# SyncE's order of transfers in an attention kernel: large transfers moved or held until the rows of maxima have landed

## The chip, the cores and the metric

One core of a Trainium2 chip runs the whole program. The metric is the device time of one execution in microseconds. The kernel before took 3002.06 us (median of 3 runs, 3001.97 to 3004.32); the profiled execution took 2997.17 us.

## The reference

```python
x = x + attn(layernorm(x), ctx)      # x: 16 x 512 x 512; 16 heads of 32; ctx as keys and values
#   q = ln(x) wq.T + bq;  k = ctx wk.T + bk;  v = ctx wv.T + bv
#   softmax(where(mask == 0, -1e9, q k.T / sqrt(32))) v, then wo.T + bo
x = x + experts(layernorm(x))        # 8 experts, each takes its 1024 best tokens of 8192
#   y = (silu(xg w1.T) * (xg w3.T)) w2.T, weighted by a softmax over the 1024, added to x
```

## The kernel before, in words

Attention comes first, then the experts; the change is in `attention` alone. A batch (16 of them) is cut into 8 **units**: unit u works on the four heads of group u // 2 and on one half (256) of the queries, and the code is unrolled over all 128 units. Every engine has its own program, written out by hand, and meets the others at semaphores. Each engine works strictly in its own order, so whatever stands behind a waiting instruction waits too.

**One unit on TensorE** (`body` of `tensor`). The softmax needs the maximum of every score row before the exponentials, so the scores are made twice. `scores_max` (L485) makes the scores of the *next* unit in eight pieces, pair 0 to 3 by query tile 0 and 1, and VectorE's `maximum` (L849) reduces each one; a piece of pair p waits for VectorE to have read the piece of pair p - 1. `maxima` (L502) transposes the 4 x 256 maxima. ScalarE copies a high part (`maxima_hi`, L694), VectorE makes the low part (`maxima_lo`, L853), and ScalarE issues two DMAs of 4 KB (`stack_max`, L687) that put these two **rows of maxima** under the stacked queries `qs`. They raise `mx_rows`. `scores_exp` (L495) of the unit then gives scores with the maximum already subtracted, in 4 key tiles by 2 pairs of heads; the first of them waits for `mx_rows`, and each for ScalarE to have emptied its half of the bank (`exp_done`). `exponentials` (L664) takes the exponential, GpSimd adds the key tiles up in three steps (`add_up`, L996), `probs_v` (L515) and `sums` (L523) make values and denominators, and VectorE divides (`normalise`, L860 and L862). Between these pieces TensorE does **jobs** in two places of a unit ("a" and "b", with small ones beside them): the projections of this and the next batch, the transposes of normalised tokens, the output projection `o` of the batch before. The table `JOBS` fixes them:

```python
JOBS = [
    {"a": ("v", 2), "b": ("v", 3)},
    {"a": ("k", 3), "b": ("q", 3)},
    {"a": ("o", 0), "b": ("o", 1), "bs": ("lt", 0)},
    {"a": ("o", 2), "b": ("o", 3), "as": ("lt", 1), "bs": ("lt", 2)},
    {"a": ("k", 0), "b": ("q", 0), "as": ("lt", 3), "bs": ("rt", 0)},
    {"a": ("k", 1), "b": ("q", 1), "as": ("rt", 1), "bs": ("rs", 0)},
    {"a": ("k", 2), "b": ("q", 2), "as": ("rt", 2), "bs": ("rt", 3)},
    {"a": ("v", 0), "b": ("v", 1), "as": ("rs", 1)},
]
```

**SyncE** issues every other transfer, in order, in one queue. `stack` (even units) copies the q and k parts of the next group from DRAM into `qs` and `ks`: six DMAs of 256 KB. `spill_k` and `spill_q` write a group's parts to DRAM (512 KB each). `stack_row` makes three 4 KB copies of the mask row, `load_x` and `load_residual` read 1 MB each (tokens of the next batch into `tok`, the residual into `tok2`), `load_ctx` 256 KB a tile, `load_keep` the mask (256 KB), `store_x2` writes the attention output, `store_xn` the normalised sum (1 MB), `store_router` the router's scores (two DMAs of 4 KB).

**The residual.** GpSimd's `residual_bias` (L983) adds the output bias to the four tiles of `tok2` after the load; VectorE adds a tile to the job `o` of the same number (L823, from `fill("a", "k", "o")` or at the start of the next unit) and raises `x2_done`; `statistics2` (L838) and `moments2` (L844) take mean and variance of the sum, GpSimd's `inverse_sigma` makes 1 / sigma, ScalarE's `normed2` applies it. `statistics` (L867) does the same for `tok`. GpSimd's `ctx_rest` (L963) makes the low part of the context; the key projection of the next batch (unit 4) waits for all four tiles. `k_rest` (L979) makes the low part of k, and `spill_k` waits for it.

Of the kernel before, what the change touches and what calls it, by code (L numbers as in the profile page):

```python
# [35 lines left out]
def attention(nc, x, ctxT, mask, wT, bq, bk, bv, bo, wgT, out, xn_dram, router_dram, q_parts, k_parts):  # L36
# [6 lines left out]
    B, S, D = x.shape  # L43
    H, DK = 16, 32
    CT = D // P
    KT = S // P
    HG = P // DK
    NG = H // HG
# [13 lines left out]
    with ExitStack() as ctx:  # L62
# [206 lines left out]
        def _(sp):  # L269
# [6 lines left out]
            def load_x(b):  # L276
                sp.dma_start(tok[:, :, :], x[bass.ds(b, 1)].rearrange("o (t p) d -> p (o t) d", p=P)).then_inc(x_in, 16)
# [5 lines left out]
            def load_ctx(b, t):  # L283
                sp.dma_start(ctx_f[:, t % 2, :], rows(ctxT, b, t)).then_inc(ctx_in[t % 2], 16)

            def load_residual(b):
                sp.dma_start(tok2[:, :, :], x[bass.ds(b, 1)].rearrange("o (t p) d -> p (o t) d", p=P)).then_inc(xres_in, 16)

            def spill_q(g, t):
                sp.wait_ge(q_hi_done, g + 1)  # L290
                sp.wait_ge(q_lo_done, g + 1)
                sp.dma_start(q_parts[t], q_st[:, :, :].bitcast(F32)).then_inc(q_spill, 16)

            def spill_k(g, t):
                sp.wait_ge(k_hi_done, g + 1)
                sp.wait_ge(k_lo_done, g + 1)
                sp.dma_start(k_parts[t], k_st[:, :, :].bitcast(F32)).then_inc(k_spill, 16)
# [11 lines left out]
            def stack_row(b, par):  # L309
                sp.wait_ge(row_done, 2 * b + par + 1)  # L310
                for h in range(1, HG):
                    sp.dma_start(ks[ROWS_MASK:ROWS_MAX, par, h, :].bitcast(F32), ks[ROWS_MASK:ROWS_MAX, par, 0, :].bitcast(F32)).then_inc(row_stack, 16)

            def store_x2(b, t):
                sp.wait_ge(x2_done, KT * b + t + 1)
                sp.dma_start(rows(out, b, t), tok2[:, t, :]).then_inc(x2_out[t // 2], 16)
# [31 lines left out]
            for t in (1, 2):  # L348
                spill_k(t, t)
                spill_q(t, t)  # L350

            def body(b, first, last):
                for u in range(UNITS):
                    unit = UNITS * b + u
                    if u in (5, 6, 7) and not last:
                        spill_k(NG * (b + 1) + u - 5, u - 5)
                    if u % 2 == 0 and not (last and u == 6):
                        stack(NG * b + u // 2 + 1, (u // 2 + 1) % NG)
                    if u == 0:
                        stack_row(b, 1)  # L360
                        if not last:


                            sp.wait_ge(xT_lo_done, KT * (b + 1))
                            load_x(b + 1)
                            load_ctx(b + 1, 0)
                            load_ctx(b + 1, 1)
                    if u == 2:
                        if not last:
                            for t in range(2, CT):  # L370
                                sp.wait_ge(ctx_lo_done, CT * (b + 1) + t - 1)
                                load_ctx(b + 1, t)
                        spill_k(NG * b + 3, 3)
                        spill_q(NG * b + 3, 3)
                    if u == 3 and not first:
                        store_x2(b - 1, 0)
                        store_x2(b - 1, 1)
                    if u == 4 and not first:
                        store_x2(b - 1, 2)
                        store_x2(b - 1, 3)  # L380
                    if u in (5, 6, 7) and not last:
                        spill_q(NG * (b + 1) + u - 5, u - 5)
                    if u == 6:
                        if not last:
                            stack_row(b + 1, 0)
                    if u == 7:
                        if not first:

                            sp.wait_ge(xn2_out, 16 * b)
                            sp.wait_ge(xnT_done, KT * b)  # L390
                        load_residual(b)
                        if not first:
                            store_router(b - 1, 1)
                    if u == 2 and not last:
                        load_keep(b + 1)
                    if u == 6 and not first:
                        store_xn(b - 1)
                        store_router(b - 1, 0)
                    if u == 7 and not first:
                        sp.wait_ge(rscore_out, 32 * RS * b)  # L400
                        sp.sem_inc(rscore_seen, 1)

            over_batches(sp, B, body)

# [400 lines left out]
        def _(dve):  # L805
# [87 lines left out]
            def body(b, first, last):  # L893
                table = jobs_of(first, last)
                for u in range(UNITS):
                    unit = UNITS * b + u
                    has_next = not (last and u == UNITS - 1)
                    has_prev = not (first and u == 0)

                    def fill(place, *kinds):  # L900
                        if place in table[u] and table[u][place][0] in kinds:
                            kind, t, n = table[u][place]
                            read(b, kind, t, ps_job[BANK[place]], job_base(b) + n + 1)

                    if has_next:
                        maximum(unit + 1, 0)

                    if u > 0 and "b" in table[u - 1] and table[u - 1]["b"][0] in "qo":
                        kind, t, n = table[u - 1]["b"]
                        read(b, kind, t, ps_job[1], job_base(b) + n + 1)  # L910
                    if u == 1 and not last:
                        statistics(b + 1, (2,))
                    if has_next:
                        maximum(unit + 1, 1)
                    fill("as", "lt", "rs")
                    if u == 1 and not last:
                        statistics(b + 1, (3,))
                    if u in (3, 4) and not first:
                        statistics2(b, 2 * u - 5)
                    if has_next:  # L920
                        maximum(unit + 1, 2)
                    if u == 1 and not last:
                        moments(b + 1)
                    if u == 4 and not first:
                        moments2(b)
                    if has_next:
                        maximum(unit + 1, 3)
                    fill("a", "k", "o")
                    if has_next:
                        maxima_lo(unit + 1)  # L930
                    if has_prev:
                        normalise(unit - 1, (u - 1) % UNITS)
                    fill("bs", "lt", "rs")
                    if u in (2, 3) and not first:
                        statistics2(b, 2 * u - 4)
                    if u == 0 and not last:
                        statistics(b + 1, (0, 1))
# [13 lines left out]
        def _(pool):  # L951
# [72 lines left out]
            def body(b, first, last):  # L1024
                table = jobs_of(first, last)
                for u in range(UNITS):
                    unit = UNITS * b + u
                    if not (first and u == 0):
                        add_up(unit - 1, 2)
                    for w in OUTPUTS[u]:  # L1030
                        if not (first and w < 0):
                            output_lo(UNITS * b + w, w % UNITS)
                    if u == 0 and not first:
                        for t in range(1, KT):
                            residual_bias(b - 1, t)
                    if u == 1 and not last:
                        inverse_sigma(0, mv1, KT * (b + 2), rstd1, 4 * (b + 1))
                    if u == 4 and not first:
                        inverse_sigma(1, mv2, KT * b, rstd2, 4 * (b - 1))
                    if u == 3 and not last:  # L1040
                        keep_from_mask(b + 1)
                        ctx_rest(b + 1, 2)
                        ctx_rest(b + 1, 3)
                    add_up(unit, 0)
                    if "a" in table[u] and table[u]["a"][0] == "k":
                        k_rest(group(b, table[u]["a"][1]))
                    if u == 1 and not last:
                        ctx_rest(b + 1, 0)
                        ctx_rest(b + 1, 1)
                    add_up(unit, 1)  # L1050
                    if u == UNITS - 1:
                        residual_bias(b, 0)

            over_batches(pool, B, body)
# [722 lines left out]
```

## Time and profile before

| what | value |
|---|---|
| median of 3 runs | 3002.06 us |
| the profiled execution | 2997.17 us; its span from first to last instruction 2995.2 us |
| set-up and first batch | 0 to 172.05 us |
| batches 1 to 14, which repeat | 172.05 to 1660.76 us, 106.3 us a batch |
| last batch and end of attention | 1660.76 to about 1787 us |
| experts | from there to the end |

In the rows below a timeline row gives start and duration in us, engine, line, operation, out<-in, shapes, how many were merged, and in brackets the idle time of the engine just before it and what ended that. SPq and ACTq are DMA issues. PEld is TensorE's weight load, which runs beside PE. A unit starts with its first L495; in batch 8, from which most rows come, units 0 to 4 start at 916.03, 929.18, 941.82, 955.06 and 968.72 us.

### The profile page before, as it was taken

The page shows a single profiled execution, that of the slowest core. Times are in us where ns is not written, and L with a number is a line of the kernel's source. Part 1 is how long each engine was busy: PE and PEld are TensorE (multiplying, and loading weights), DVE is VectorE, ACT ScalarE, POOL GpSimd, SP SyncE. Part 2 cuts the span into 40 slices and gives each one's busy share as a digit, 9 for nine tenths or more (in the row PEclk, how much of TensorE's full clock was granted, in tenths as well). Part 3 has the DMA queues.
Part 4 walks back from the last instruction along what each step waited for, and adds up shares of the span by engine and source line. Part 5 has one row for each costly group of instructions (what it writes and reads, how often), then busy time and mean ns, then how long its engine had stood idle before and what let it go on. Part 6 is the DMA issues. An engine that isn't in the chain of part 4 may idle for free. (4 is left out here: it accounts for less than half of the span.)

```text
span 2995.2 us, 47479 instructions
## 1 busy us (share of the span) xinstructions
PE 2803.3 (94%) x17985; PEld 2175.1 (73%) x17985; DVE 1805.2 (60%) x2818; ACT 1299.6 (43%) x2202; POOL 1519.3 (51%) x1004
## 2 busy tenths in 40 slices
PE   5999999999999999999999961899999999999998
PEld 3677777777777777777777741688888888788887
DVE  4777777777777777777777748534344353535331
ACT  3555656565565566566556531222223232222221
POOL 2787787788778778778777742111111111111111
PEclk8999999999999999999999985899999999999999
DMA  5355555546545564554655421132333241323321
GB/s 176 111 152 164 157 142 157 158 133 174 164 124 158 152 174 130 168 151 125 172 164 145 122 93 56 57 84 65 89 73 84 56 112 37 103 56 84 86 37 18
DMA packets 147817, 349.02 MB, mean 117 GB/s; under 512 B 16496, under 2 KB 18032, under 8 KB 141488
## 3 DMA queue, kind: packets, MB, share of 16 engines
q1 hardware_dynamic: 131248, 311.93, 35.6%
q0 software_dynamic: 14336, 33.56, 6.3%
q8 instruction: 117, 1.92, 0.3%
q10 hardware_dynamic: 2048, 1.05, 0.1%
q14 instruction: 68, 0.56, 0.1%
HBM read 227.33 MB, written 117.70 MB: 115 GB/s over the span
## 5 line engine op out<-in xcount | busy, mean ns | idle before, releaser
L664 ACT ACTIVATE probs<-ps_exp 128x512 f32<-128x512 f32 x1024 | 610.5, 598 | 439.0 <-PE ps_exp L495 427.1
L849 DVE TENSOR_REDUCE mx<-ps_max 128x1 f32<-128x512 f32 x1024 | 670.3, 685 | 169.4 <-PE ps_max L485 164.0
L996 POOL TENSOR_TENSOR psumk<-psumk,probs 128x1024 f32<-128x1024 f32 x256 | 613.1, 2395 | 27.9 <-ACT probs L664 2.2
L1694 POOL DMA_INDIRECT out<-y,idx_out x64 | 102.8, 1606 | 920.8 <-DVE y L1590 710.3
L996 POOL TENSOR_TENSOR psumk<-probs 128x1024 f32<-128x1024 f32 x128 | 304.8, 2381 | 338.6 <-PE ps_av L523 312.4
L495 PEld LDWEIGHTS ps_exp<-qs,ks 100*128 100x128 f32 x2048 | 366.6, 190 | 144.2 <-DMA qs<-rows 48.7
L495 PE MATMUL ps_exp<-qs,ks 100*128 100x256 f32 x2048 | 434.5, 295 | 30.0 <-DMA qs<-rows 27.8
L485 PE MATMUL ps_max<-ks,qs 98*128 98x512 f32 x1024 | 398.8, 410 | 16.1 <-DVE mx L849 11.3
L1448 PE MATMUL ps_h<-exT_hi,ew_hi 128*128 128x512 f32 x1024 | 402.2, 393 | 1.5 <-DVE exT_lo L1566 1.5
L1448 PE MATMUL ps_h<-exT_lo,ew_hi 128*128 128x512 f32 x1024 | 399.6, 390 | 0.0
L1448 PE MATMUL ps_h<-exT_hi,ew_lo 128*128 128x512 f32 x1024 | 399.1, 390 | 0.0
L860 DVE RECIPROCAL at_f<-ps_av 128x256 f32<-128x256 f32 x128 | 225.0, 1758 | 123.5 <-PE ps_av L523 123.5
L1524 ACT ACTIVATE silu<-ps_h 128x512 f32<-128x512 f32 x128 | 76.3, 596 | 460.8 <-PE ps_h L1448 460.8
L515 PE MATMUL ps_av<-probs,v 128*32 128x256 f32 x4096 | 271.8, 383 | 1.0 <-ACT probs L664 1.0
L1574 DVE TENSOR_TENSOR g_f<-ps_h,silu 128x512 f32<-128x512 f32 x128 | 88.3, 690 | 291.8 <-ACT silu L1524 291.8
L485 PEld LDWEIGHTS ps_max<-ks,qs 98*128 98x128 f32 x1024 | 184.9, 189 | 55.6 <-DVE mx L849 31.6
L1448 PEld LDWEIGHTS ps_h<-exT_hi,ew_hi 128*128 128x128 f32 x1024 | 192.7, 188 | 41.5 <-issue 1.9
L1448 PEld LDWEIGHTS ps_h<-exT_hi,ew_lo 128*128 128x128 f32 x1024 | 192.8, 188 | 40.4
L1448 PEld LDWEIGHTS ps_h<-exT_lo,ew_hi 128*128 128x128 f32 x1024 | 192.8, 188 | 39.0
L1466 PE MATMUL ps_y<-ew_hi,g_hi 128*128 128x512 f32 x512 | 204.7, 400 | 0.0
L515 PEld LDWEIGHTS ps_av<-probs,v 128*32 128x32 f32 x4096 | 120.1, 110 | 113.7 <-issue 46.3
L1466 PE MATMUL ps_y<-ew_hi,g_lo 128*128 128x512 f32 x512 | 200.0, 391 | 0.0
(206 smaller groups left out, 4918.2 us busy)
## 6 DMA issues: line engine op xcount, KB each, us to landing
qs<-q_parts SPq DMA_DIRECT2D x192, 256.0 KB, 4.6
ks<-k_parts SPq DMA_DIRECT2D x192, 256.0 KB, 6.7
w_stage<-in_weights SPq DMA_DIRECT2D x48, 1024.0 KB, 5.0
tok<-in_x SPq DMA_DIRECT2D x32, 1024.0 KB, 6.8
k_parts<-k_st SPq DMA_DIRECT2D x64, 512.0 KB, 3.0
q_parts<-q_st SPq DMA_DIRECT2D x64, 512.0 KB, 6.0
ctx_f<-in_ctx SPq DMA_DIRECT2D x64, 256.0 KB, 7.4
out<-tok SPq DMA_DIRECT2D x64, 256.0 KB, 4.3
```

The source lines that it names most:

```text
L485: nc.tensor.matmul(ps_max[:, qt, :], qs[0:ROWS_MAX, par, pair, q], ks[0:ROWS_MAX, par, pair, :], start=True, stop=True).then_inc(sc_max, 1)
L495: last = nc.tensor.matmul(ps_exp[:, h, :], ks[0:ROWS, par, h, kt * P:(kt + 1) * P], qs[0:ROWS, par, h, q0:q0 + QW], start=True, stop=True)
L515: last = nc.tensor.matmul(av[h * DK:(h + 1) * DK, 0, :], v[:, kt, (g * HG + h) * DK:(g * HG + h + 1) * DK], probs[:, kt, h, :], start=(kt ...
L664: nc.scalar.activation(probs[:, kt, h, :], ps_exp[:, h, :], ACT.Exp, scale=SCALE).then_inc(exp_done, 1)
L849: nc.vector.tensor_reduce(out=mx[:, qt, pair:pair + 1], in_=ps_max[:, qt, :], axis=AX_X, op=ALU.max).then_inc(max_done, 1)
L860: nc.vector.reciprocal(at_f[:, u % 2, :], ps_av[u % 2][:, 1, :]).then_inc(recip_done, 1)
L996: nc.gpsimd.tensor_tensor(out=psumk[:, :, :], in0=probs[:, 0] if step == 0 else psumk[:, :, :], in1=probs[:, step + 1], op=ALU.add).then_i ...
L1448: last = nc.tensor.matmul(ps_h[ht % 2][j][:, :], l[:, c, f], r[:, c, :], start=(c == 0 and i == 0), stop=(c == CT - 1 and i == 2))
L1466: last = nc.tensor.matmul(ps_y[t % 2][:, :], l[:, ht, s], r[:, f, :], start=(ht == 0 and i == 0), stop=(ht == HT - 1 and i == 2))
L1524: nc.scalar.activation(silu[:, ht % 2, :], ps_h[ht % 2][0][:, :], ACT.Silu).then_inc(silu_done, 1)
L1574: nc.vector.tensor_tensor(out=g_f[:, ht % 2, :], in0=ps_h[ht % 2][1][:, :], in1=silu[:, ht % 2, :], op=ALU.mult).then_inc(g_f_done, 1)
L1694: pool.indirect_dma_start(out=out, out_offset=bass.IndirectOffsetOnAxis(ap=idx_out[:, i:i + 1], axis=0), in_=y[:, i % HTT, :], in_offset=N ...
```

## The change

SyncE gets a wait of its own, `rows_landed(unit)`: it holds until the rows of maxima of unit + 1 have landed. Behind it now stand the context tiles (units 0 and 2), the mask, the residual's load (unit 0 of the next batch instead of unit 7), and the stores of router scores and normalised tokens (unit 6). `load_x` goes to unit 5 for the batch after next, the spills of k go one unit up in the order, the mask row's copies stand before the spill of k in unit 6. GpSimd's `residual_bias` goes from units 7 and 0 to unit 2. VectorE's `statistics2` of tile 1 goes behind the four maxima in unit 3, that of tile 3 behind the third in unit 4, `moments2` behind the fourth.

```diff
@@ sync, body
+            def rows_landed(unit):
+                sp.wait_ge(mx_rows, MX_ROWS * (unit + 2))
-                    if u in (5, 6, 7) and not last:
-                        spill_k(NG * (b + 1) + u - 5, u - 5)
                     if u % 2 == 0 and not (last and u == 6):
                         stack(NG * b + u // 2 + 1, (u // 2 + 1) % NG)
                     if u == 0:
                         stack_row(b, 1)
+                        if first:
+                            sp.wait_ge(xT_lo_done, KT)
+                            load_x(1)
+                        rows_landed(unit)
                         if not last:
-                            sp.wait_ge(xT_lo_done, KT * (b + 1))
-                            load_x(b + 1)
                             load_ctx(b + 1, 0)
                             load_ctx(b + 1, 1)
+                        if not first:
+                            load_residual(b - 1)
+                    if u == 1:
+                        spill_k(NG * b + 3, 3)
                     if u == 2:
+                        spill_q(NG * b + 3, 3)
+                        rows_landed(unit)
                         if not last:
                             for t in range(2, CT):
                                 sp.wait_ge(ctx_lo_done, CT * (b + 1) + t - 1)
                                 load_ctx(b + 1, t)
-                        spill_k(NG * b + 3, 3)
-                        spill_q(NG * b + 3, 3)
+                            load_keep(b + 1)
...
+                    if u == 5 and b + 2 < B:
+                        sp.wait_ge(xT_lo_done, KT * (b + 2))
+                        load_x(b + 2)
                     if u in (5, 6, 7) and not last:
                         spill_q(NG * (b + 1) + u - 5, u - 5)
+                    if u == 6 and not last:
+                        stack_row(b + 1, 0)
+                    if u in (4, 5, 6) and not last:
+                        spill_k(NG * (b + 1) + u - 4, u - 4)
                     if u == 6:
-                        if not last:
-                            stack_row(b + 1, 0)
+                        rows_landed(unit)
+                        if not first:
+                            store_router(b - 1, 0)
+                            store_xn(b - 1)
                     if u == 7:
                         if not first:
+                            store_router(b - 1, 1)
+                            sp.wait_ge(rscore_out, 32 * RS * b)
+                            sp.sem_inc(rscore_seen, 1)
                             sp.wait_ge(xn2_out, 16 * b)
                             sp.wait_ge(xnT_done, KT * b)
-                        load_residual(b)
...
+                        if last:
+                            load_residual(b)
@@ vector, body
-                    if u in (3, 4) and not first:
-                        statistics2(b, 2 * u - 5)
                     if has_next:
                         maximum(unit + 1, 2)
                     if u == 1 and not last:
                         moments(b + 1)
                     if u == 4 and not first:
-                        moments2(b)
+                        statistics2(b, 3)
                     if has_next:
                         maximum(unit + 1, 3)
+                    if u == 4 and not first:
+                        moments2(b)
                     fill("a", "k", "o")
+                    if u == 3 and not first:
+                        statistics2(b, 1)
                     if has_next:
                         maxima_lo(unit + 1)
@@ gpsimd, body (add_up(unit - 1, 2) and output_lo stand before the first of these)
-                    if u == 0 and not first:
-                        for t in range(1, KT):
-                            residual_bias(b - 1, t)
+                    if u == 2 and not first:
+                        residual_bias(b - 1, 0)
+                        residual_bias(b - 1, 1)
...
                     add_up(unit, 0)
+                    if u == 2 and not first:
+                        residual_bias(b - 1, 2)
...
                     add_up(unit, 1)
-                    if u == UNITS - 1:
+                    if u == 2 and not first:
+                        residual_bias(b - 1, 3)
+                    if last and u == UNITS - 1:
                         residual_bias(b, 0)
```

## Rows read from the trace of the kernel before

**Rows 1.** Busy time by stretch, units 0 and 4 of batch 8; last: PEclk, DMA share, GB/s.
```profile
916.03:929.18 13.15, 12.25 (x92) 9.00 (x90) 8.48 (x13) 7.84 (x15) 13.01 (x9) 1.00 0.90 242
...
968.72:982.34 13.62, 13.36 (x99) 9.93 (x98) 10.68 (x21) 8.79 (x17) 10.36 (x10) 1.00 0.63 156
```

**Rows 2.** Waits of PE, then PEld, batches 1 to 14: total us, times, longest us.
```profile
PE ps_exp L495 <- DMA qs<-rows: 26.4, 39, 1.4
PE ps_max L485 <- DVE mx L849: 7.5, 28, 0.3
...
PEld ps_exp L495 <- DMA qs<-rows: 44.5, 42, 1.8
...
PEld ps_max L485 <- DVE mx L849: 21.2, 34, 0.7
```

**Rows 3.** Timeline of ACT: the first unit of all, then batch 8, units 0, 2 and 3.
```profile
69.78 1.81 ACTq L687 DMA_DIRECT2D qs<-rows  x2
...
923.88 1.20 ACTq L687 DMA_DIRECT2D qs<-rows  x2
...
949.73 1.20 ACTq L687 DMA_DIRECT2D qs<-rows  x2
950.97 0.81 ACT L668 ACTIVATE tok<-tok,shift,rstd 128x512 f32<-128x512 f32 x1 [1.28 <-DVE rows L853]
952.90 0.60 ACT L639 ACTIVATE xT_hi<-ps_job 128x512 fp32r<-128x512 f32 x1 [1.11 <-PE ps_job L466]
953.40 1.28 ACT L664 ACTIVATE probs<-ps_exp 128x512 f32<-128x512 f32 x2
...
959.11 0.63 ACT L651 ACTIVATE ctx_hi<-ctx_f 128x512 fp32r<-128x512 f32 x1
```

**Rows 4.** Timeline of PE: starts of the first unit, of units 1 and 3; L485 in unit 3.
```profile
72.74 0.79 PE L495 MATMUL ps_exp<-qs,ks 100*128 100x256 f32 x2 [0.55 <-DMA qs<-rows]
...
929.18 0.50 PE L495 MATMUL ps_exp<-qs,ks 100*128 100x256 f32 x2 [0.90 <-DMA qs<-rows]
...
955.06 0.50 PE L495 MATMUL ps_exp<-qs,ks 100*128 100x256 f32 x2 [0.56 <-DMA qs<-rows]
...
960.71 0.50 PE L485 MATMUL ps_max<-ks,qs 98*128 98x512 f32 x1 [0.26 <-DVE mx L849]
```

**Rows 5.** Timeline of DVE, batch 8: end of unit 0, units 2, 3 and 7.
```profile
928.51 1.29 DVE L867 BATCH_NORM_STATS2 stats<-tok 128x6 f32<-128x512 f32 x2 [1.08 <-DMA tok<-in_x]
...
948.22 0.68 DVE L823 TENSOR_TENSOR tok<-ps_job,tok 128x512 f32<-128x512 f32 x1
949.73 0.41 DVE L853 TENSOR_TENSOR rows<-ps_max,rows 4x256 fp32r<-4x256 f32 x1 [0.82 <-ACT rows L694]
...
959.38 0.68 DVE L838 BATCH_NORM_STATS2 stats<-tok 128x6 f32<-128x512 f32 x1
...
1012.99 0.60 DVE L829 COPY rows<-ps_job 8x128 f32<-8x128 f32 x2 [0.29 <-PE ps_job L456]
```

**Rows 6.** Timeline of POOL, batch 8, units 1 to 3, and the end of attention.
```profile
941.35 1.31 POOL L979 TENSOR_TENSOR k_st<-k_st 128x512 fp32r<-128x512 f32 x1
...
945.10 4.96 POOL L996 TENSOR_TENSOR psumk<-psumk,probs 128x1024 f32<-128x1024 f32 x2
...
961.19 2.54 POOL L963 TENSOR_TENSOR ctx_lo<-ctx_f,ctx_hi 128x512 fp32r<-128x512 f32 x2
...
1751.38 1.26 POOL L983 TENSOR_TENSOR tok<-tok,bo_row 128x512 f32<-128x512 f32 x1
```

**Rows 7.** Timeline of SP, batch 8: the spill of k at the start of unit 7.
```profile
1009.12 0.35 SPq L297 DMA_DIRECT2D k_parts<-k_st  x1
```

**Rows 8.** The page, DMA issues: how many, KB each, median us from issue to landing.
```profile
ctx_f<-in_ctx SPq DMA_DIRECT2D x64, 256.0 KB, 7.4
...
normed<-tok SPq DMA_DIRECT2D x16, 1024.0 KB, 8.8
k_st<-in_mask SPq DMA_DIRECT2D x16, 256.0 KB, 3.3
```

More of the change, by code:

```diff
@@ L380, in body @@
                         store_x2(b - 1, 3)
+                    if u == 5 and b + 2 < B:
+                        sp.wait_ge(xT_lo_done, KT * (b + 2))
+                        load_x(b + 2)
                     if u in (5, 6, 7) and not last:
                         spill_q(NG * (b + 1) + u - 5, u - 5)
+                    if u == 6 and not last:
+                        stack_row(b + 1, 0)
+                    if u in (4, 5, 6) and not last:
+                        spill_k(NG * (b + 1) + u - 4, u - 4)
                     if u == 6:
-                        if not last:
-                            stack_row(b + 1, 0)
+                        rows_landed(unit)
+                        if not first:
+                            store_router(b - 1, 0)
+                            store_xn(b - 1)
                     if u == 7:
                         if not first:
+                            store_router(b - 1, 1)
+                            sp.wait_ge(rscore_out, 32 * RS * b)
+                            sp.sem_inc(rscore_seen, 1)
                             sp.wait_ge(xn2_out, 16 * b)
                             sp.wait_ge(xnT_done, KT * b)
-                        load_residual(b)
[L392 to L401, printed above, removed]
+                        if last:
+                            load_residual(b)
             over_batches(sp, B, body)
```

## The prediction

> **What bounds the kernel now.** I read the busy time by stretch first, unit by unit. In unit 0 of batch 8 TensorE is busy for 12.25 of 13.15 us, in unit 4 for 13.36 of 13.62, and the granted clock is 1.00, the upper of its two levels (2.4 GHz), in both [rows 1]. A batch lasts as long as TensorE's stream of instructions, so all that can be won is its idle time. The waits of TensorE over batches 1 to 14 then show that there are only two kinds [rows 2]. The first exponent matmul of a unit waits for a DMA into `qs` 39 times (26.4 us), and a score piece waits for a maximum of VectorE 28 times (7.5 us). A matmul's idle counts from the modelled end of the one before, so 26.4 and 7.5 are low; the weight load's entries, 44.5 and 21.2, hold idle that the matmuls cover, so they are high. I take 33 and 12, nearer to the matmuls: 45 us in all, 3.2 a batch.
>
> The timelines say where. 39 waits in 14 batches are about three a batch: at the start of unit 1 (0.90 in batch 8), of unit 3 (0.56), and of unit 7. What is late is the second row of maxima. ScalarE issues two in 1.20 us, the second some 0.6 before that row's end. In the first unit of all the second leaves at about 71.0 [rows 3] and its matmul starts at 72.74 [rows 4]: 1.7 us. In unit 0 of batch 8 it leaves at 924.5 and the matmul starts at 929.18, in unit 2 at 950.35 and 955.06: 4.7 us each. The DMA engines' share is 0.90 (242 GB/s) in unit 0; in unit 4 it is 0.63 [rows 1], and the unit behind that does not wait. So the rows of maxima are late where SyncE has much queued.
>
> A rule speaks against this reading. The Trainium skill, page "DMA: Bandwidth & Descriptors", section "Queues, rings and completion order", states that each DMA engine goes round-robin between the issuers' rings, packet by packet; by it a 4 KB transfer on ScalarE's own ring would hardly queue behind SyncE's, and holding SyncE's back would gain nothing. The trace does not agree (1.7 against 4.7 us).
>
> **The change part by part.** SyncE issues the same transfers; it gains three waits a batch, and what stands behind each is late on purpose.
>
> *Unit 0 to 1.* The 1 MB token load is gone and two context tiles are held; `stack` and the mask copies stay in front. The rows leave at 924.5 and land 1.7 later, or up to 4.7 if the stack still drains. Without its wait of 1.07 (0.90 and the covered 0.17) unit 1 would start at 928.1, so 3.6 us suffice, and I take the whole wait as gone. Behind SyncE's wait stand the context (wanted at the end of unit 1) and the residual (wanted in unit 2, over 20 us later): nothing lost. VectorE's 1.08 us wait for tokens [rows 5] goes too, but unit 1 starts as much earlier, so its first maximum stays as late against TensorE; 0 to 0.3 lost, I take 0.1.
>
> *Unit 6 to 7.* The 1 MB store of normalised tokens is held, and I take this wait as gone too. The first router scores now leave behind the spill of k, which GpSimd's part of k sets and which left at 1009.12 [rows 7]. Two issues later that is about 1010.1, landing 1.7 to 4.7 later, at 1011.8 to 1014.8. VectorE needs their buffer at 1012.99 [rows 5], about 0.75 earlier with the wait gone. It has some slack; 0 to 1.5 a batch, I take 0.2, near the quiet end, for only one spill is in front.
>
> *Unit 2, the residual.* This is where I expect the price. GpSimd comes to unit 2 with k's rest from 941.35, two context rests and two additions that end at 945.10 + 4.96 = 950.06 [rows 6]. The first `residual_bias`, 1.26 us long, now stands behind them and ends at 951.3. VectorE's sum of `o` 0 waits for it and stands ahead of `maxima_lo`: it moves from 948.22 to 951.4, and `maxima_lo` from 949.73 to 952.0, past the 0.82 us that it used to idle [rows 5]. The second row leaves at 952.5 instead of 950.35. ScalarE waits to issue it, and behind that issue stand a normalisation (0.81), a transposed copy (0.60) and two exponentials (1.28) [rows 3]. One after the other from 953.1, starts 0.5 to 0.7 apart, the first exponential ends at 954.95; unit 3's first exponent matmul needs its bank. The row itself lands at 954.2 if quiet. Without waiting unit 3 would start at 955.06 - 0.73 = 954.3. So about 0.6 is lost where 0.73 was: holding transfers wins nothing here. Bounds: nothing lost, or 2.9, if the row takes the loaded 4.7 us and lands at 957.2. The spill of k also stands ahead of this unit's stack now and makes it some 1.5 us later; I cost that at nothing, since unit 3 starts late anyway, and at most at 0.8.
>
> *Units 3 and 4, VectorE.* `statistics2` at 959.38 [rows 5] stood ahead of the third pair and cost the 0.26 (0.43 with the covered part) of 960.71 [rows 4]; unit 4 has the same. Behind the maxima it fits into the wait for ScalarE's copy in unit 3; in unit 4 the fourth pair slips by 0.6, which is covered by the matmuls before the transposes. Both waits go. But `normalise` of unit 2 starts 1.4 later, so the first maximum in unit 3 does too, and the second pair waits about 0.3 a batch.
>
> *GpSimd's load.* The four bias additions (5.0 us) now lie in its fullest stretch, while units 7 and 0, where they stood, had idle time. `ctx_rest`, which ended at 961.19 + 2.54 = 963.73 [rows 6], ends 4.0 later. TensorE's first k projection wants it at about 968.8 in unit 4: covered by 1.1 us, no cost; past that every microsecond is one of TensorE's.
>
> *The held context.* Its last two tiles leave when unit 3 starts, near 955. ScalarE splits the first at 959.11 [rows 3]. 256 KB took 7.4 us in the crowded queue and 3.3 for the mask, which had little in front [rows 8]. I take 3.3: no wait.
>
> *Ends.* The last batch's residual now waits for a 1 MB store (8.8 us median [rows 8]) that used to go a unit earlier. 0 to 8.8; I take 0, since GpSimd wants it at 1751.38, 10 us after the last unit began [rows 6].
>
> **Sum.** 45 gained; 14 x (0.1 + 0.2 + 0.6 + 0.3) = 17 given back; 28 net. The profiled execution took 2997.2, so 2969; the median of the runs is 4.9 us (0.16%) higher, so 2974 against it. 0.2% (6 us) is about what a measurement of this kernel can tell from no change.
>
> **The rivals.** *All of it is won*: GpSimd's late sum costs TensorE nothing, because ScalarE or VectorE catch up. For it: I summed the chain from starts that overlap a little; against: ScalarE has no idle left in it after the issue. 3002 - 45 = 2957. *The rows stay late*: round-robin rules and the cause is another (by the Trainium skill's rule above); then only VectorE's 12 less 8 given back is left: 2998. *The late sum costs more*: the row is late and also slow, or the stack is: 1.8, halfway to the bound, instead of 0.6, 14 x 1.2 = 17 more, 2991. *Slower*: the held context tiles take the 7.4 us of the crowded queue. They land at 962.4; ScalarE stands 3.3 at its split in unit 3, its exponentials behind it, and TensorE loses all but the half microsecond that it has in hand, 2.8 a batch, 39 us: 3013. The point from which it decides is a landing later than 6.6 us after issue, where the loss passes the 2.0 a batch won elsewhere. Against it: in front of them the queue has drained, since the rows of maxima have landed.
>
> **How the numbers follow.** My forecast has 0.62, all won 0.14, late and slow 0.11, rows still late 0.07, slower 0.06. Only the last is slower by over 0.2% and only the fourth within it; a little of the third goes there as well. The range runs from the full gain to the dearer late sum, with 3 us of room at either end: 2954 to 2994.
>
> **What would show it.** Right: TensorE's waits for DMA into `qs` fall from 39 to under 15, all at the start of unit 3; VectorE idles about 3 us before the sum of `o` in unit 2, ended by GpSimd; no score piece waits at the third pair in units 3 and 4; DMA share below 0.8 in unit 0. Wrong: waits at units 1 and 7 of the old length (the rule above), ScalarE idle before its context split, or TensorE waiting for `ctx_lo` in unit 4.

## The result and the profile after

| | before | after |
|---|---|---|
| median of 4 runs | 3002.01 us | 2967.55 us (2965.54 to 2969.42) |
| ratio | | 0.9885, 95% interval 0.9868 to 0.9903 |
| the profiled execution | 2997.17 us | 2966.71 us, span 2964.7 us |
| batches 1 to 14 | 1488.71 us | 1455.55 us |

The change takes 1.15% off; 2974 was forecast. The repeating batches give 33.2 us in the profiled pair and all else takes 2.7 back.

Waits of TensorE (PE) and of its weight load (PEld), batches 1 to 14 of the kernel after: total us, times, longest us.

```profile
PE ps_exp L507 <- ACT probs L676: 6.1, 10, 0.9
PE ps_exp L507 <- DMA qs<-rows: 2.1, 3, 1.1
...
PEld ps_exp L507 <- DMA qs<-rows: 12.6, 14, 1.6
...
PEld ps_max L497 <- DVE mx L861: 6.7, 25, 0.3
```

Against [rows 2], the 39 waits for a row of maxima are 3, and the 28 of a score piece for a maximum are gone from the matmuls. What is new is the first line: ten times TensorE stands for ScalarE's exponentials. These ten and the three are all at the start of unit 3. Of the 25 in the last line, 14 are in unit 1 and 11 in unit 3.

Busy time by stretch, kernel after: length, then PE, PEld, DVE, ACT, POOL (with counts), granted clock, DMA share, GB/s. First the 14 batches, then units 0, 1, 2 and 4 of batch 8, last unit 4 of the last batch.

```profile
172.18:1627.73 1455.55, 1444.72 (x10977) 1095.46 (x10976) 1096.58 (x1737) 877.17 (x1597) 1159.28 (x743) 1.00 0.56 155
899.97:912.07 12.10, 12.10 (x92) 9.20 (x91) 8.51 (x13) 7.03 (x14) 7.87 (x5) 1.00 0.66 151
912.07:924.61 12.54, 12.41 (x92) 9.31 (x91) 10.13 (x20) 7.63 (x15) 9.65 (x9) 1.00 0.33 111
924.61:937.92 13.31, 12.71 (x96) 9.48 (x94) 9.41 (x14) 8.08 (x15) 13.17 (x9) 1.00 0.75 198
...
951.30:964.30 13.00, 13.00 (x99) 9.97 (x98) 10.69 (x21) 8.78 (x17) 12.04 (x11) 1.00 0.67 164
...
1676.81:1690.01 13.20, 11.43 (x71) 6.21 (x70) 9.51 (x18) 7.47 (x15) 11.75 (x10) 0.74 0.64 161
```

Unit 0 was 13.15 us with TensorE busy for 12.25 [rows 1]; it is 12.10 now and busy throughout. Its DMA share fell from 0.90 to 0.66. Only unit 2 still has idle time to speak of, 0.60 us.

The table below is counted from the traces: from the first exponent matmul of a unit to that of the next, mean of batches 1 to 14, us. Its other columns are the runs that are told of further down.

| unit | before | after | early_bias | spill_order | stats_early | all_three | no_hold | x_back | stat_back | hold_before |
|---|---|---|---|---|---|---|---|---|---|---|
| 0 | 13.40 | 12.09 | 12.09 | 12.08 | 12.09 | 12.09 | 13.46 | 12.37 | 12.08 | 12.08 |
| 1 | 12.34 | 12.54 | 12.54 | 12.54 | 12.15 | 12.16 | 12.19 | 13.27 | 12.54 | 18.82 |
| 2 | 13.07 | 13.39 | 12.87 | 12.54 | 12.91 | 12.57 | 15.36 | 13.36 | 13.43 | 13.05 |
| 3 | 13.65 | 13.34 | 13.03 | 13.02 | 13.06 | 13.02 | 14.03 | 13.38 | 13.90 | 13.65 |
| 4 | 13.62 | 13.02 | 13.02 | 13.01 | 13.02 | 13.02 | 13.02 | 13.02 | 13.61 | 13.60 |
| 5 | 13.37 | 13.37 | 13.37 | 13.37 | 13.37 | 13.38 | 13.37 | 13.37 | 13.37 | 13.37 |
| 6 | 13.55 | 12.97 | 12.98 | 13.07 | 12.96 | 12.92 | 12.98 | 13.08 | 13.07 | 13.63 |
| 7 | 13.34 | 13.25 | 13.25 | 13.25 | 13.25 | 13.26 | 13.26 | 13.25 | 13.26 | 13.34 |
| batch | 106.34 | 103.97 | 103.14 | 102.89 | 102.80 | 102.40 | 107.68 | 105.10 | 105.27 | 111.55 |

Units 0, 3, 4 and 6 win; units 1 and 2 give back. Unit 2 got longer than before, and the timeline of its engines in batch 8 of the kernel after says why (start, duration, engine, line; in order of the chain).

```profile
927.92 4.93 POOL L1010 TENSOR_TENSOR psumk<-psumk,probs 128x1024 f32<-128x1024 f32 x2
...
932.81 2.51 POOL L997 TENSOR_TENSOR tok<-tok,bo_row 128x512 f32<-128x512 f32 x2
...
934.19 0.69 DVE L835 TENSOR_TENSOR tok<-ps_job,tok 128x512 f32<-128x512 f32 x1 [3.09 <-POOL tok L997]
934.91 0.41 DVE L865 TENSOR_TENSOR rows<-ps_max,rows 4x256 fp32r<-4x256 f32 x1
...
932.54 3.40 ACTq L699 DMA_DIRECT2D qs<-rows  x2
935.99 0.82 ACT L680 ACTIVATE tok<-tok,shift,rstd 128x512 f32<-128x512 f32 x1 [3.48 <-DVE rows L865]
936.71 0.58 ACT L651 ACTIVATE xT_hi<-ps_job 128x512 fp32r<-128x512 f32 x1
937.19 1.07 ACT L676 ACTIVATE probs<-ps_exp 128x512 f32<-128x512 f32 x2
...
937.92 0.47 PE L507 MATMUL ps_exp<-qs,ks 100*128 100x256 f32 x2 [0.60 <-ACT probs L676]
```

GpSimd's two additions end at 932.85, its first `residual_bias` about 934.1. VectorE idles 3.09 us for it, then writes the low half of the maxima. ScalarE, in order, stands 3.48 us at the issue of the second row; its normalisation, copy and exponentials come behind. Unit 3 starts when the first of these exponentials has ended, so unit 2 is long.

### The profile page after: what moved, and what is told of

It reads as the page before. It is cut to its first block and busy times, and to the rows that moved or that the text cites. A ratio compares the mean times of both kernels' runs of the same rounds, so it can differ in the third digit from the quotient of the medians.

```text
span 2964.7 us, 47510 instructions
## 1 busy us (share of the span) xinstructions
PE 2797.3 (94%) x17985; PEld 2184.4 (74%) x17985; DVE 1800.7 (61%) x2818; ACT 1293.4 (44%) x2202; POOL 1519.1 (51%) x1004
## 3 DMA queue, kind: packets, MB, share of 16 engines
q10 hardware_dynamic: 2048, 1.05, 0.1%
```

## The experiments

Each kernel is the kernel after with one edit, but for the last. Two sorts of numbers judge them: the table above, and the time from ScalarE's issue of the second row to the last of its completion events in the trace, called the row's landing time (median of 14 batches).

### no_hold: SyncE holds nothing

```diff
             def rows_landed(unit):
-                sp.wait_ge(mx_rows, MX_ROWS * (unit + 2))
+                return
```

> The changed kernel with rows_landed doing nothing: the order of SyncE's transfers stays, nothing is held. Theory (what is queued in front delays a 4 KB row of maxima): in unit 0 the context tiles and the residual (1.5 MB) go out right behind the stack, the second row takes over 4 us instead of 1.7 and unit 0 takes about 1.2 us longer (13.3 instead of 12.09); in unit 2 the context and the mask add 0.75 MB, 0.5 to 1 us; unit 6 stays as it is, because the spill of k in front of that wait leaves only when unit 7 starts and so holds the stores by itself. Together 1.7 to 2.2 us a batch, 24 to 31 us: 2991 to 2998. Rival (each DMA engine serves the issuers' rings in turn, so held transfers do not matter; the gain came from the order and from VectorE): no difference, 2967.

It takes 3026.25 us, ratio 1.0087 to the kernel before, 1.007 to 1.0104: slower than both kernels, and 28 us above the range expected. TensorE's waits for the rows in batches 1 to 14, then by stretch units 0, 2 and 3 of batch 8 and unit 3 of batch 10:

```profile
PE ps_exp L507 <- DMA qs<-rows: 52.0, 28, 3.4
```
```profile
931.37:944.47 13.10, 12.22 (x91) 8.99 (x89) 9.54 (x15) 7.82 (x15) 8.92 (x5) 1.00 0.89 242
956.65:971.29 14.64, 12.80 (x95) 9.50 (x94) 10.74 (x16) 8.42 (x15) 14.50 (x10) 1.00 0.88 249
971.29:984.34 13.05, 13.05 (x98) 10.10 (x99) 10.47 (x17) 7.80 (x15) 13.03 (x8) 1.00 0.07 26
...
1184.64:1199.27 14.63, 14.63 (x98) 11.29 (x99) 9.52 (x15) 7.83 (x15) 12.73 (x9) 0.88 0.06 20
```

The waits are back at units 1 and 3, 14 times each. Unit 0 loses 1.37 us, all that it had won, as expected. The row's landing time at unit 1 is 4.99 us; in the kernel after it is 1.69. Unit 6 loses nothing, also as expected: its stores stand behind a spill that GpSimd releases late, so that order alone holds them. Unit 2 loses 1.97, more than the 0.5 to 1 expected: there the row leaves late, by GpSimd's sum, and then takes 4.62 on top. Unit 3 loses 0.69, which was not expected. In eight of the 14 batches its granted clock is 0.80 to 0.88 in the mean, so part of it ran at the lower level (1.2 GHz), and it takes 14.57 to 15.91 us; TensorE had stood for 2.2 to 3.4 us at its start. In the six batches with a clock of 1.00 it takes 13.05 to 13.08, after stands of 1.8 to 2.9. Without the wait, the rest of the change is a loss of 0.9%. That the rows were late for a reason other than SyncE's queue falls with this run.

### x_back: the token load in unit 0 again

```diff
                     if u == 0:
                         stack_row(b, 1)
+                        if not first and not last:
+                            sp.wait_ge(xT_lo_done, KT * (b + 1))
+                            load_x(b + 1)
                         rows_landed(unit)
...
-                    if u == 5 and b + 2 < B:
-                        sp.wait_ge(xT_lo_done, KT * (b + 2))
-                        load_x(b + 2)
```

> The changed kernel with the 1 MB load of tokens back in unit 0, behind the mask copies and in front of the wait (it was moved to unit 5). Theory: with 1 MB behind the stack the queue drains near 12 us of unit 0, the second row of maxima takes 3 to 4.5 us instead of 1.7, and unit 0 takes 0.3 to 1.0 us longer; VectorE waits for the tokens again, under 1 us; 5 to 14 us in all, 2972 to 2981. Rival (round-robin): no difference in unit 0, 2967.

It takes 2982.28 us, ratio 0.9933 (0.9916 to 0.9949), just above what was expected. Batch 8, units 0 and 1, then VectorE's first statistics of the tokens in unit 1:

```profile
912.38:924.47 12.09, 12.09 (x92) 9.18 (x90) 7.81 (x11) 7.03 (x14) 7.88 (x5) 1.00 0.85 221
924.47:938.01 13.54, 12.63 (x92) 9.31 (x90) 10.92 (x21) 7.63 (x15) 9.64 (x9) 1.00 0.40 119
```
```profile
924.67 1.29 DVE L878 BATCH_NORM_STATS2 stats<-tok 128x6 f32<-128x512 f32 x2 [0.89 <-DMA tok<-in_x]
```

With 1 MB in front of the row and the context and residual behind, the landing time is 3.77 us, about what unit 1 can bear: unit 0 loses 0.28 in the mean. The larger price is in unit 1, 0.73: VectorE waits for the tokens with the maxima behind it. (It is 0.56 without batch 1, where the granted clock of that unit is 0.89.) So the move of the load to unit 5 pays mostly by having the tokens there in time, and the hold of the context by letting the rows through.

### hold_before: the hold of unit 0 alone, in the kernel before

```diff
+            def rows_landed(unit):
+                sp.wait_ge(mx_rows, MX_ROWS * (unit + 2))
...
                         if not last:
+                            rows_landed(unit)
                             sp.wait_ge(xT_lo_done, KT * (b + 1))
                             load_x(b + 1)
```

> The kernel before with only the wait of unit 0 added: the token load and the two context tiles go out when the rows of maxima of unit 1 have landed. Theory: unit 0 loses its wait (13.4 to 12.1 us), but the tokens, 1 MB sent 10.2 us into unit 0, land 4 to 6 us into unit 1, VectorE's statistics at the end of unit 0 wait for them ahead of all of unit 1's maxima, and unit 1 takes 4 to 5 us longer: 2.5 to 4 us a batch more in the sum, 3035 to 3060. So the hold pays only with the load moved to unit 5. Rival: VectorE catches up within unit 1 and the hold alone gains 1.3 us a batch: 2984.

It takes 3083.39 us, one run, beyond the range expected. Unit 0 is 12.08, as short as in the kernel after; unit 1 is 18.82. TensorE's and VectorE's waits from 172 to 1700 us, then unit 1 of batch 8 by stretch:

```profile
PE ps_max L490 <- DVE mx L854: 67.5, 42, 5.0
DVE stats L872 <- DMA tok<-in_x: 61.6, 14, 5.1
```
```profile
978.40:997.19 18.79, 14.44 (x91) 10.87 (x90) 11.11 (x21) 7.62 (x15) 10.22 (x10) 0.82 0.22 80
```

The held tokens land 4 to 5 us after VectorE wants them. The miss against 4 to 5 us a batch is in the last row: the granted clock of the stretch is 0.82, so part of it ran at the lower level, and TensorE was busy for 14.44 us with what took it 12.41 in the kernel after. The stall cost 2 us a second time. Another 12 us lie in the first batch, which is that much longer than in the kernel before. A hold is only worth something if what it holds is not wanted soon.

### stat_back: VectorE's order of before in units 3 and 4

```diff
+                    if u in (3, 4) and not first:
+                        statistics2(b, 2 * u - 5)
                     if has_next:
                         maximum(unit + 1, 2)
...
-                    if u == 4 and not first:
-                        statistics2(b, 3)
+                    if u == 4 and not first:
+                        moments2(b)
                     if has_next:
                         maximum(unit + 1, 3)
...
-                    if u == 3 and not first:
-                        statistics2(b, 1)
```

> The changed kernel with VectorE's order of before: statistics2 of tiles 1 and 3 ahead of the third pair of maxima in units 3 and 4, moments2 ahead of the fourth. Theory: the third pair holds up a score piece again, 0.4 to 0.9 us in unit 3 (VectorE comes late into it) and 0.45 to 0.6 in unit 4: 12 to 21 us, 2980 to 2988. Rival: VectorE's place matters only together with the late rows, so that with the rows early nothing or less than 0.2 us a unit comes back: 2967 to 2972.

It takes 2985.18 us, ratio 0.9943 (0.9926 to 0.996), within the expected range. TensorE's wait, batches 1 to 14, then unit 3 of batch 8:

```profile
PE ps_max L497 <- DVE mx L861: 7.4, 28, 0.3
```
```profile
949.21:963.18 13.97, 13.71 (x99) 10.05 (x99) 11.60 (x19) 8.20 (x16) 13.97 (x9) 1.00 0.28 96
```

The 28 waits of [rows 2] are back, and units 3 and 4 are 0.56 and 0.59 longer: VectorE's half of the change is worth some 17 us, although the wait's own line shows 7.4.

### early_bias: the first residual sum's GpSimd part earlier

GpSimd has idle time in unit 1, and the residual is there by then. If its late addition is what costs unit 2, doing it ahead of `add_up(unit, 0)` of unit 1 frees the row.

```diff
                     if u == 2 and not first:
-                        residual_bias(b - 1, 0)
                         residual_bias(b - 1, 1)
...
+                    if u == 1 and not first:
+                        residual_bias(b - 1, 0)
                     add_up(unit, 0)
```

> The changed kernel with one thing moved: GpSimd's first residual_bias of a batch goes from unit 2 (behind the addition that ends 8.2 us into it) to unit 1, into GpSimd's idle 2.3 us before its first addition there; the residual has landed by then. Theory: GpSimd's late bias is what delays VectorE's sum of o 0 (it idles 3.1 us before it), maxima_lo and the second row of maxima in unit 2, and the exponentials behind that issue. Then the idle goes, the second row leaves at about 8.5 us of unit 2 instead of 10.75, unit 2 takes about 12.5 instead of 13.3 us and unit 3 some 0.2 less: about 1.0 us a batch, 14 us, 2953. Rival: the rows are late in unit 2 anyway, since the spill of k stands ahead of the stack there and the queue holds 2.5 MB until past 12 us: the row then leaves at 8.5 but lands near 12.7, unit 2 takes 12.7 to 13.0, and only 4 to 9 us are won.

It takes 2957.4 us, ratio 0.9853 (0.9836 to 0.9869). The sum of `o` 0, the low half of the maxima and the issue of the row in unit 2 of batch 8, and that unit by stretch:

```profile
927.08 0.68 DVE L835 TENSOR_TENSOR tok<-ps_job,tok 128x512 f32<-128x512 f32 x1
...
928.61 0.41 DVE L865 TENSOR_TENSOR rows<-ps_max,rows 4x256 fp32r<-4x256 f32 x1 [0.85 <-ACT rows L706]
...
928.60 1.20 ACTq L699 DMA_DIRECT2D qs<-rows  x2
```
```profile
920.67:933.37 12.70, 12.70 (x95) 9.51 (x93) 9.94 (x15) 8.47 (x15) 12.56 (x8) 1.00 0.79 207
```

VectorE's idle time of 3.09 is gone and 10 us are won, 0.5 a batch in unit 2 and 0.3 in unit 3. But unit 2 ends at 12.87 and not at the 12.5 of the theory: the row leaves 2.2 us sooner and now takes 4.14 to land. Both had a part: GpSimd's sum was the later of two obstacles, and the rival's spill behind it the next.

### spill_order: early_bias, with the spill of k behind the stack and the spill of q behind the row

```diff
-                    if u == 1:
-                        spill_k(NG * b + 3, 3)
                     if u == 2:
-                        spill_q(NG * b + 3, 3)
+                        spill_k(NG * b + 3, 3)
                         rows_landed(unit)
...
                             load_keep(b + 1)
+                        spill_q(NG * b + 3, 3)
```

> early_bias with the spills of group 3 put elsewhere: the spill of k behind unit 2's stack instead of ahead of it, the spill of q behind the wait and the context and mask loads. Theory: in early_bias the second row of maxima in unit 2 takes 4.1 us because the spill of k, the stack and the spill of q (2.5 MB) are still draining; with only 2 MB in front, issued from the unit's start, it takes 1.7 to 2.5 us, and unit 2 goes from 12.87 to 12.5 us: 5 us in all, 2952. Rival: something else sets unit 2 (ScalarE's or GpSimd's chain): it stays at 12.9, 2957.

It takes 2949.14 us, ratio 0.9823 (0.9808 to 0.9838). Unit 2 of batch 8, by stretch:

```profile
916.64:929.16 12.52, 12.52 (x95) 9.63 (x94) 9.78 (x15) 8.32 (x15) 12.38 (x8) 1.00 0.72 185
```

The mean is 12.54, where 12.5 was expected, and the landing time falls from 4.14 to 1.83 us. The place of two 512 KB spills made the difference. The spill of q no longer leaves ahead of the row; the spill of k still does, but no longer holds up the stack, which leaves 1.6 us sooner in the unit than in the kernel after. The run doesn't tell the two moves apart. Of the 8 us between the medians of early_bias and this run, the 14 batches give 3.5 in the profiled pair, and 2.6 lie in the first batch, where the granted clock of early_bias was lower (0.96 against 0.98).

### stats_early and all_three: the 0.4 us of unit 1

The first has early_bias in it, the second spill_order too; both move VectorE's last two statistics of the next tokens from unit 1 to the end of unit 0, and the first two further forward in unit 0, where VectorE has idle time and the tokens, loaded since unit 5, are there.

```diff
-                    if u == 1 and not last:
+                    if u == 1 and first:
                         statistics(b + 1, (2,))
...
+                    if u == 0 and not first and not last:
+                        statistics(b + 1, (0, 1))
...
                     if u == 0 and not last:
-                        statistics(b + 1, (0, 1))
+                        statistics(b + 1, (0, 1) if first else (2, 3))
```

> early_bias with VectorE's statistics of the next batch's tokens moved, which the early load allows: tiles 0 and 1 behind unit 0's maxima, where VectorE waits for ScalarE's copy, tiles 2 and 3 at the end of unit 0, none in unit 1 (the first batch keeps its order). Theory: in unit 1 the two statistics stand between the pairs of maxima and cost TensorE 0.28 at the second pair; without them unit 1 goes from 12.54 to about 12.15 us: 5 us, 2952. Rival: what VectorE saves there comes back, because the statistics push maxima_lo of unit 0 and with it the rows: unit 0 0.2 to 0.4 longer, no gain.

It takes 2953.03 us, ratio 0.984 (0.9825 to 0.9855). Unit 1 falls to 12.15.

> The early first bias, the spills of group 3 behind the stack, and the early statistics together. If the three terms are independent: a batch of 103.14 - 0.37 - 0.39 = 102.4 us, 10 to 11 us less than early_bias: 2947. Rival: one of the moves makes the next thing late (GpSimd's context rests for the key projection of unit 4, or the rows in unit 0) and less than 5 us come of both.

It takes 2947.79 us, ratio 0.9819 (0.9805 to 0.9832). By stretch, the 14 batches and units 1 and 2 of batch 8 of all_three:

```profile
170.44:1604.00 1433.56, 1433.46 (x10978) 1093.36 (x10976) 1100.41 (x1737) 880.54 (x1597) 1159.73 (x743) 1.00 0.56 158
...
899.27:911.43 12.16, 12.16 (x91) 9.24 (x90) 9.22 (x18) 7.63 (x15) 10.92 (x10) 1.00 0.34 114
911.43:923.98 12.55, 12.55 (x95) 9.63 (x94) 9.78 (x15) 8.33 (x15) 12.41 (x8) 1.00 0.71 193
```

TensorE has no idle time left that the profile shows: 1433.46 of 1433.56 us. In the kernel after, the same work stood as 1444.72 us of busy time, so some 11 us of waits had been counted as busy there; the ends of matmuls are modelled. The gains add up unit by unit. This version beats both kernels. Against spill_order its batches are 0.49 us shorter, 6.9 us in 14; the medians differ by 1.35 only, less than the spread of the runs (2941.89 to 2948.14, and 2946.05 to 2950.07), so that last step is shown by the units, not by the totals.

## Why the prediction was right

The mechanism and the sign hold, the size within 7 us. A batch by the terms of the sum (forecast against measured, minus is a gain):

- *Rows of units 1 and 7*: 33 us over three waits, less the 0.73 of unit 3, is -1.63 a batch; units 0 and 6 measured -1.31 and -0.58. no_hold shows that unit 0's came from the hold; unit 6's came from the order of the queue and not from its wait. The forecast had not told the two apart.
- *VectorE in units 3 and 4*: 12 us in 14 batches (0.86 a batch) and 0.3 given back is -0.56; measured -0.31 and -0.60. This is the term of the gain that was mis-sized most. Without any wait both units take 13.02 (spill_order), so before they lost 0.63 and 0.60, 17 us in 14 batches: midway between the 12 taken and the weight loads' 21.2 [rows 2]. The 0.3 given back in unit 3 came as forecast (13.34 less 13.02), and early_bias shows it to hang on unit 2's late normalisation.
- *Unit 2*: won 0.73, lost 0.6, net -0.13; measured +0.32. Each link of the chain came out: VectorE's sum was to begin 9.6 us after the unit's start and did, the second row to leave at 10.7 and it left at 10.73 (932.54 + 3.40 - 0.6, less 924.61), and in batch 8 the first exponential, not the row, ended the wait at 13.31 where 13.13 was forecast. By spill_order's 12.54 the wait cost 0.85, and what it replaced was 0.53, not 0.73. The stack, 1.6 us later behind the spill of k, was priced at nothing, and here ScalarE ended ten of the waits and the row three; once GpSimd's sum is early, the stack and the spill of q cost 0.33 together (early_bias 12.87, spill_order 12.54).
- *Unit 1*: +0.1 forecast, +0.19 measured. stats_early shows that all of it, and 0.2 that was there before, were VectorE's statistics ahead of the maxima.
- *Router scores*: 0.2 forecast, nothing lost. VectorE does wait for their transfer, 11 times, 5.1 us in 14 batches, but has the slack; unit 7 is 0.09 shorter.
- *Held context*: 3.3 us from issue to landing forecast; 2.64 and 3.38 for the two in batch 8, and ScalarE does not wait. The rival on the slower side had no ground; where its mechanism is real is hold_before, with tokens in place of context.
- *GpSimd's context rest*: 4 us later and covered by 1.1 was forecast; it ends at 949.96 and unit 4 starts at 951.30, so it is covered by 1.3.
- *Ends*: 0 forecast. The residual of the last batch, which this term was about, came in time: GpSimd's addition begins 10.1 us into the last unit in both kernels. But the last batch is 1.45 longer, below, and 1.05 come behind the last unit's start, a stretch in which the ten traces differ by 1.4 among themselves.

The sum is -2.02 forecast, -2.37 measured. The terms miss by -0.26 (rows), -0.35 (VectorE), +0.45 (unit 2), +0.09 (unit 1) and -0.29 (router scores). These misses partly cancel, so that the sum comes this near is in part luck. The rival "all of it is won" gives 2957; that is what early_bias runs at, by undoing the very step that the forecast priced. The rule of the Trainium skill, page "DMA: Bandwidth & Descriptors", section "Queues, rings and completion order", that each DMA engine takes the issuers' rings in turn, packet by packet, would have left no_hold as fast as the kernel after; it is 59 us slower, so the traces do not agree with what the prediction drew from it.

## What to carry to other kernels

A small transfer that an engine waits for should not be issued behind bulk that nobody wants soon, even where the bulk stands in another engine's queue: hold the bulk until the small one has landed, but first move what is wanted soon out of the held part. The Trainium skill, page "DMA: Bandwidth & Descriptors", section "Rules for kernel authors", advises to issue a DMA early and to wait late; here that was right for the tokens (hold_before) and wrong for context, residual and spills (no_hold, spill_order). On an engine that works in order, an operation that waits for a slow neighbour goes behind those that others wait for, or its input is made earlier where the neighbour is idle.

## What was not expected of the hardware

The landing time of 4 KB on ScalarE's queue follows what SyncE has outstanding. At unit 1, with the same `stack` and mask copies in front, it was 1.69 us with nothing else, 3.77 with 1 MB (x_back), 4.99 with 1.5 MB (no_hold). The Trainium skill, page "DMA: Bandwidth & Descriptors", section "Queues, rings and completion order", also states that a semaphore's increment is an ordered write, which lands only after every earlier write of that DMA engine, across its queues. By that rule a row could wait for the bulk's writes even where the rings take turns.

The packets in the traces tell the row's data from its semaphore. SyncE's queue is q1 there and ScalarE's q10, and two rows are 16 packets. Below are the packets that start in unit 0 of batch 8 from the issue of the first row on: the first 3.9 us in no_hold, then the first 2.07 us in the kernel after (queue, packets, MB, share of the 16 DMA engines).

```profile
q1 hardware_dynamic: 715, 1.39, 103.0%
```
```profile
q1 hardware_dynamic: 25, 0.03, 6.2%
q10 hardware_dynamic: 16, 0.01, 1.4%
```

In no_hold 715 packets of SyncE start in that time and none of the rows'. In the median of the 14 batches the last packet of the rows' data starts 1.34 us after the second issue in the kernel after, 2.98 in x_back and 4.12 in no_hold; the last completion event follows 0.35, 0.79 and 0.87 us behind that. So of the 3.3 us that no_hold adds, 2.8 pass before the data starts, and the ordered write can have added some 0.5 at most. Why the turns of the rings did not let the rows in sooner is not shown.

A clock that falls is a second price on a stall. In hold_before it came with TensorE's waits of up to 5.0 us for VectorE, in no_hold behind its waits of 2.2 to 3.4 us for the rows, though not behind each of that length: what decides between them is not shown.

In the last batch of the kernel after, unit 2 is 12.73 us instead of 12.20, because its row lands 4.1 us after issue (in spill_order, with the spills elsewhere, it lands in 2.0 and the unit takes 12.17). Unit 4 is 13.21 instead of 12.27, with a granted clock of 0.74 (the last row by stretch above): the lower level for part of it. Those two are the 1.45 us by which the last batch is longer. The fall of the clock in unit 4 is not new with the change. The kernel before has one there too, and x_back has none:

```profile
1709.33:1721.59 12.26, 10.10 (x71) 5.62 (x70) 9.40 (x18) 7.39 (x15) 10.58 (x10) 0.86 0.72 173
```
```profile
1696.83:1708.01 11.18, 8.73 (x71) 5.32 (x70) 9.51 (x18) 7.41 (x15) 10.24 (x10) 1.00 0.78 191
```

With one trace a kernel, it stays open whether the change or the single execution decides how far the clock falls there. Not tried: the hold of unit 2 or of unit 6 by itself, and the mask row's copies ahead of the spill by themselves.
